# Where VectorE adds the residual of the cross-attention among the blocks of V

**Profiler page.** How to read it: one execution, slowest core, us unless ns; L and a number is a source line. 1 busy time by engine, 2 the same in 40 slices (tenths; PEclk the granted TensorE clock), 3 DMA queues, 4 the chain that set the end, 5 groups by cost and what they waited for, 6 DMA issues and landing times. The chain is left out here.

```text
span 2452.2 us, 75074 instructions
## 1 busy us (share of the span) xinstructions
PE 2330.9 (95%) x28192; PEld 2058.7 (84%) x28192; DVE 1682.1 (69%) x4736; ACT 1299.0 (53%) x3163; POOL 647.5 (26%) x490
## 2 busy tenths in 40 slices
PE   7999999999999999999999999999996899999998
PEld 5888888888888888888888888888885687788886
DVE  7756666676677666766666666666665667766756
ACT  4466665666666556666655666666553333333331
POOL 0043233223323322332343224323321001111110
PEclk9999999999999999999999999999997999999999
DMA  5444444444443444444444444444445011111101
GB/s 189 155 133 156 139 133 150 137 139 133 153 147 125 150 137 142 138 151 141 135 135 152 134 138 141 154 139 133 149 143 173 18 52 36 43 43 46 43 30 52
DMA packets 172940, 296.62 MB, mean 121 GB/s; under 512 B 20436, under 2 KB 102356, under 8 KB 172884
## 3 DMA queue, kind: packets, MB, share of 16 engines
q1 hardware_dynamic: 172884, 295.85, 37.8%
HBM read 203.50 MB, written 92.27 MB: 121 GB/s over the span
## 5 line engine op out<-in xcount | busy, mean ns | idle before, releaser
L175 POOL TENSOR_TENSOR split_lo<-raw,split_hi 128x512 fp32r<-128x512 f32 x256 | 340.0, 1350 | 1222.5 <-DVE raw L159 1222.4
L996 PE MATMUL b_ps<-split_hi,wk_lo 128*128 128x256 f32 x1024 | 289.4, 283 | 52.0 <-DVE b_x L904 52.0
L707 ACT ACTIVATE b_sm<-b_sm,b_rinv 128x256 f32<-128x256 f32 x512 | 218.8, 499 | 213.6 <-DVE b_rinv L788 213.6
L996 PE MATMUL b_ps<-wv_hi,split_hi 128*128 128x256 f32 x1024 | 297.3, 290 | 0.0
L996 PE MATMUL b_ps<-wv_hi,split_lo 128*128 128x256 f32 x1024 | 292.3, 285 | 4.6
L996 PE MATMUL b_ps<-split_hi,wk_hi 128*128 128x256 f32 x1024 | 292.7, 286 | 3.1 <-DVE b_kt L939 3.1
L699 ACT ACTIVATE b_sm<-b_sm,b_low 128x257 f32<-128x257 f32 x512 | 254.7, 500 | 74.3 <-DVE b_low L774 74.3
L996 PE MATMUL b_ps<-wv_lo,split_hi 128*128 128x256 f32 x1024 | 287.6, 281 | 0.0
L996 PE MATMUL b_ps<-split_lo,wk_hi 128*128 128x256 f32 x1024 | 286.4, 280 | 0.0
L175 POOL TENSOR_TENSOR split_lo_rest<-sums,split_hi_rest 128x512 fp32r<-128x512 f32 x192 | 245.2, 1306 | 22.5 <-ACT split_hi_rest L166 22.5
L774 DVE CUSTOM_DVE_ANT_0 b_sm<-b_ps,b_mask 128x257 f32<-128x257 f32 x512 | 189.8, 420 | 77.9 <-issue 77.9
(11 more groups left out here) (198 smaller groups left out, 6024.5 us busy)
## 6 DMA issues: line engine op xcount, KB each, us to landing
raw<-ctx_dram SPq DMA_DIRECT2D x128, 514.0 KB, 4.7
p_scratch<-b_turned SPq DMA_DIRECT2D x128, 512.0 KB, 2.6
b_pt<-p_scratch SPq DMA_DIRECT2D x512, 128.0 KB, 2.9
b_mask_raw<-mask_dram SPq DMA_DIRECT2D x256, 64.2 KB, 2.3
a_x<-x_dram SPq DMA_DIRECT2D x8, 1024.0 KB, 5.3
b_qt<-q_scratch SPq DMA_DIRECT2D x64, 128.0 KB, 2.1
b_x<-x_dram SPq DMA_DIRECT2D x32, 256.0 KB, 5.0
x_scratch<-b_x SPq DMA_DIRECT2D x32, 256.0 KB, 5.1
```

Of the source, the lines that this page charges most:

```text
L175: pool.tensor_tensor(w["x_lo"][par][i], w["x_sum"][i], w["x_hi"][par][i].bitcast(F32), ALU.subtract).then_inc(w["x_lo_done"], 1)
L707: act.activation(sm[:, h, g, 0:NK], sm[:, h, g, 0:NK], ACT.Copy, scale=rinv[:, h, g:g + 1]).then_inc(norm_done, 1)
L996: last = pe.matmul(bank(i)[:, a, :], one[:, d, rows], two[:, d, :], start=(n < 4 and (a, d, k) == (0, 0, 0)), stop=((a, d, k) == (1, 1, 2) ...
```

**Old kernel.**

- median of 3 runs: 2455.8 us (2455.63 to 2456.58)
- profiled execution, its own time: 2453.93 us
- span of the profiled execution: 2452.2 us
- granted TensorE clock, mean: 0.973 of full speed
- TensorE (PE) busy: 2330.9 us (95%)
- VectorE (DVE) busy: 1682.1 us (69%)
- ScalarE (ACT) busy: 1299.0 us (53%)
- GpSimd (POOL) busy: 647.5 us (26%)
- mean DMA rate: 121 GB/s

**Task.**

```python
def _L0_xattn_ref(query, key, value, mask, Wq, bq, Wk, bk, Wv, bv, Wo, bo):
    q = _split_heads(query @ Wq + bq)
    k = _split_heads(key @ Wk + bk)
    v = _split_heads(value @ Wv + bv)
    scores = jnp.einsum('bhqd,bhkd->bhqk', q, k) / math.sqrt(DK)
    scores = jnp.where(mask[:, None, :, :] == 0, jnp.float32(-1000000000.0), scores)
    p = jax.nn.softmax(scores, axis=-1)
    x = jnp.einsum('bhqk,bhkd->bhqd', p, v)
    x = x.transpose(0, 2, 1, 3).reshape(query.shape[0], -1, D)
    return x @ Wo + bo
...
x = x + _L0_xattn_ref(_layernorm(x, axis=-1), ctx_1024, ctx_1024, mask_BxSxS2_ik0, ...)
x = x + _L0_attn_ref(_layernorm(x, axis=-1), L0_attn_Wqkv, L0_attn_Wout)
x = x + _L0_ffn_ref(_layernorm(x, axis=-1), L0_ffn_W, L0_ffn_b, L0_ffn_logits, L0_ffn_u)
return x
```

**Modification.** In the program of VectorE, the addition of the bias to the residual (`quad_bias`) and the addition of the projection's result (`quad_out`) move: the first comes between the blocks 11 and 10 of V, the second between the blocks 10 and 01. All operations stay the same. In the last step of phase b (`project` is false), where there are no blocks, both now stand ahead of the two `self_weight_low` that split weights of phase c, where `quad_out` stood behind them.

```diff
@@ -924,9 +924,10 @@
                 quad_split()
                 turn(b2, 0, project)
                 block_11(1)
+                quad_bias()
                 block_10(1)
+                quad_out()
                 block_01(1)
-                quad_bias()
                 if not project:
                     self_weight_low(dve, w, 0)
                     self_weight_low(dve, w, 1)
@@ -934,7 +935,6 @@
 
                     dve.wait_ge(w["xl_in"], 16)
                     layer_norm(dve, w["xl"], w["xl"], w, w["xn2_done"], w["ln2_step"], 0)
-                quad_out()
 
             dve.tensor_copy(kt[:, :, :, NK:],
                             w["bk"][:].unsqueeze(2).unsqueeze(3).to_broadcast([P, C, 2, 1])).then_inc(bk_ready, 1)
```

**Estimate beforehand.** The prediction took TensorE to set the pace in phase b and summed 2455.8 - 52.0 + 4.4 = 2408.2 us, or 2409 us with a little of the wait left over. It expected 2404 to 2423 us.

**Outcome.** The edit saved 3.7% of the run time.

The kernel after takes 2364.0 us (median of 3 runs, 2363.26 to 2364.27) against 2455.8 us: 91.8 us less, a ratio of 0.9625 with the 95% interval 0.9603 to 0.9647. The forecast was 2409 us with 2404 us as the lower bound, so the gain is about twice the one forecast. The profiled span is 2362.6 us (before 2452.2, so 89.6 us less).

A forecast was written before the change was run, and what follows sets the result against it.

The forecast's parts named there:

- TensorE's wait goes away whole: Phase b loop: bias and addition, 2.13 us, move into DVE's idle 2.14 us; nearly the whole 52.0 us wait vanishes.
- What the wait was worth: Phase b, TensorE's 31 waits for the projection's addition: removing them was counted at -52.0 us.
- The end of phase b costs 4.4 us: Last quad of phase b: two weight splits now follow the addition, delaying TensorE's start of phase c by about 4.4 us.
- The way to a slower kernel: Blocks of V: moved additions delay block 01, 52.0 us wait stays, 2460.2 us; slower by over 0.2%: chance 0.03.

**Why the gain was twice what the prediction said.**

**TensorE's wait goes away whole: right.** The prediction said that bias and addition of the projection, taken out of the chain behind the last product of V, fit into 2.14 us in which DVE idled, and that the wait of TensorE (52.0 us in 31 waits) would vanish. It did: no wait of TensorE for the addition is left, and block 01 of V, the last operation of VectorE (DVE) in this chain now, still waits 0.49 us for its product. The fit was looser than forecast: the two additions take 1.65 us start to start there, and not 2.13 us.

**What the wait was worth: the step that failed.** The prediction put the worth of the pause at its idle time, -52.0 us. It was worth about 95 us. The term that the prediction left at nothing is the clock. Behind 25 of the 31 pauses the granted clock of TensorE fell from 1.00 to 0.50, the lower of its levels of 2.4 and 1.2 GHz, for about 3.4 us, in which matmuls started 0.21 us apart instead of 0.12. That took 1.5 us each time. Those stretches are gone with the pauses. This is the main cause of the doubled gain, and two runs show it from both sides. With nothing moved on DVE and the pause filled by 14 matmuls for each quad whose results nobody reads, the kernel of before fell from 2454.5 to 2417.1 us, a ratio of 0.9851, and the clock in the loop stayed at 1.00: 37 us are the clock's alone. With both additions moved but a pause of 1.71 us put back by other work on DVE, the time was 2462.3 us against 2455.1 us of before on the same chip, and 23 low stretches were back in the profiled execution.

The sum per quad can be read from the stores of the finished quads in the loop (start of the first and of the last in a window from 300 to 1700 us, with their count). Before:

```profile
L594 SPq DMA_DIRECT2D x_scratch<-b_x x26: 355/355/356, 317.2 to 1665.9; - x26
```

After:

```profile
L594 SPq DMA_DIRECT2D x_scratch<-b_x x28: 355/355/356, 312.2 to 1686.4; - x28
```

Before, with the pause filled:

```profile
L594 SPq DMA_DIRECT2D x_scratch<-b_x x27: 355/356/356, 315.5 to 1687.1; - x27
```

A quad takes 1348.7 / 25 = 53.95 us before, 1374.2 / 27 = 50.90 us after, and 1371.6 / 26 = 52.75 us with the pause filled. So 53.95 - 52.75 = 1.20 us are the clock (25 of 31 pauses x 1.5 us = 1.21), and 52.75 - 50.90 = 1.85 us the pause itself. Over 31 quads that is 37.2 + 57.4 = 94.6 us. The pause itself is 5 us more than the 52.0 us in the list of waits, as that list begins to count where a matmul ends, 0.16 us after its neighbour could have started.

The trace of before shows the same price within itself. These are the matmuls of TensorE that waited, in three passes on end:

```profile
1019.56 0.35 PE L996 MATMUL b_ps<-split_hi,wk_lo 128*128 128x256 f32 x1 [1.68 <-DVE b_x L904]
1072.31 0.35 PE L996 MATMUL b_ps<-split_hi,wk_lo 128*128 128x256 f32 x1 [1.66 <-DVE b_x L904]
1126.53 0.35 PE L996 MATMUL b_ps<-split_hi,wk_lo 128*128 128x256 f32 x1 [1.68 <-DVE b_x L904]
```

From the first to the second there is no low stretch, and the pass takes 52.75 us, as with the pause filled. From the second to the third there is one, and the pass takes 54.22 us: 1.5 us more.

One sign was on the page of before and was given no price: the mean clock of 0.973. The one quad from which the prediction read the wait, at 1019 us, could not show the rest, as it is among the six without a low stretch.

The Trainium skill, page "TensorE: Matmul & The Clock Gate", Part 1, has a table with two states of this clock, 1.2 and 2.4 GHz; the traces agree, as every low stretch in them stands at 0.50 of full speed. The same page's section "HAM oscillation — how this bites in real kernels" describes a loop whose every pass holds a wait and so restarts at the low clock, and puts the price at half of the time spent there. Here 25 of 31 passes had a low stretch. It began only 0.4 to 1.7 us behind the wait, and its price was 1.5 of 3.4 us, a little under half, since these matmuls start 0.21 us apart at the low clock and 0.12 us at the full one, which is less than double.

**The end of phase b costs 4.4 us: right in kind, nearly in size.** The prediction said that the two weight splits, now behind the last addition, would delay phase c by 4.4 us. Phase c begins 5.42 us after that addition starts, where it was 1.53 us: 3.9 us. With the old order put back for the last quad alone the wait of TensorE ahead of phase c fell from 5.5 to 1.6 us. The median fell from 2364.0 to 2358.7 us, but the intervals overlap, and 2.9 us of the difference between the two profiled executions arise ahead of the last projection, where the order plays no part. Together: 94.6 - 3.9 = 90.7 us, against 91.8 us between the medians and 89.6 us between the two profiled spans.

**The way to a slower kernel: didn't happen.** The prediction gave a small chance to the moved additions delaying block 01 by as much as they free. The bias addition took 1.12 us between the blocks of V, less than its 1.44 us behind them, and there was room left.

**What to carry to other kernels.**

A pause of TensorE that returns in every pass of a loop may cost more than its idle time: look at the granted clock directly behind it, in slices shorter than the dip and over several passes, before pricing its removal. Where such a pause can't be removed, shortening it can pay out of proportion: here the loop kept the full clock with a pause of 0.79 us in every quad, and lost it in most passes with one of 1.7 us. Where an engine works in order and an operation's inputs are ready early enough, put it into the idle time ahead of the last item of a critical chain, not behind that item.

**What the runs showed that was not expected.**

- The low clock came back in a rhythm. In the kernel of before 25 of 31 equal pauses of 1.7 us were followed by a low stretch: four or five passes in a row, then one without. Within such a row the stretch began later behind its pause each time, for example 0.5, 0.8, 1.2 and 1.6 us. In the kernel with the pause put back it was 23 of 31, in rows of up to five. With pauses of 0.19 or 0.79 us there were none in 31. Pauses between 0.79 and 1.7 us were not tried, and why a pass goes without stays open.
- Extra work made the kernel faster: 434 matmuls that nobody reads took 37 us off.
- The same bias addition over 128x512 took 1.44 us behind the blocks of V and 1.12 us between them, both with GpSimd at work, and 0.68 us in the last quad, where GpSimd did nothing. A maximum of `ot` with itself behind the blocks took 0.68 us with GpSimd at work. That GpSimd is the cause was not tested, and why the maximum was spared is open.
